# Attention over 1024 tokens: a new order of work within a head pair, and pairs of small row maxima in one bank

### Which function is being tuned?

```python
qkv = jnp.einsum('bsd,dthe->bsthe', h, w_qkv) + b_qkv
q, k, v = (qkv[:, :, 0], qkv[:, :, 1], qkv[:, :, 2])
scores = jnp.einsum('bqhe,bkhe->bhqk', q, k) / jnp.sqrt(jnp.float32(64))
scores = scores - 1000000000.0 * (1.0 - causal)
weights = jax.nn.softmax(scores, axis=-1)
answers = jnp.einsum('bhqk,bkhe->bqhe', weights, v)
x = x + ga * (jnp.einsum('bqhe,hed->bqd', answers, w_out) + b_out)
```

### Which lines change?

ORDER is rearranged: q goes before k; sum stands behind the first two maxima; v is in mid-slot, and out and shift close the slot with nothing of v between; the value products stand in five groups (the two "earlier", 0 and 1, 2 and 3, 4, 5 to 9) in place of nine. The score units are numbered anew, so that other shapes come at each place, and the "earlier" units have 384 and 512 queries instead of 128 and 256. Three pairs of masked maxima, each pair at most 512 wide together, share a bank pair, so there are nine items of maxima for twelve. The maxima of both key halves lie side by side, memory that no maximum writes holds a very low number, and one reduction over the two replaces a maximum and a multiplication by -1/SH; the constants take over the factor. The ring of probability buffers stays at four.

```diff
--- before.py
+++ after.py
@@ -120,7 +120,7 @@
     put("mask_strip", np.where(np.arange(CHUNK)[None, :] - (CHUNK - P) > r[:, None], far, 0.0))
     row = r % DH0
     put("far_rows", np.where((row[None, :] > 0) & (row[None, :] + DH0 > r[:, None]), far, 0.0))
-    put("far_keys", np.where(row[:, None] > 0, row[:, None] + DH0 == r[None, :], SH))
+    put("far_keys", np.where(row[:, None] > 0, row[:, None] + DH0 == r[None, :], -1.0))
     put("near_keys", row[:, None] + 1 == r[None, :])
     put("near_mask", np.where(row[:, None] + 1 > r[None, :DH0], far, 0.0))
     ctx, tot, pad = np.zeros((P, 32)), np.zeros((P, 32)), np.zeros((P, 1))
@@ -338,10 +338,10 @@
 
             link(nc.gpsimd.memset(chip.shift_rows[:], 0.0))
             for s in range(2):
-                link(nc.gpsimd.memset(chip.shift_rows[DH0 * s:DH0 * s + 1, :], SH))
+                link(nc.gpsimd.memset(chip.shift_rows[DH0 * s:DH0 * s + 1, :], -1.0))
 
             pool.wait_ge(loaded_const, 16)
-            nc.gpsimd.tensor_copy(chip.minus_max[:], const(chip, "far_rows").unsqueeze(1).broadcast_to([P, SEQ // P, P]))
+            nc.gpsimd.tensor_copy(chip.query_max[:], const(chip, "far_rows").unsqueeze(1).broadcast_to([P, SEQ // P, P]))
             nc.gpsimd.tensor_copy(chip.ident16[:], const(chip, "ident"))
             nc.gpsimd.tensor_copy(chip.identb[:], const(chip, "ident"))
             nc.gpsimd.tensor_copy(chip.far_keys[:], const(chip, "far_keys"))
@@ -584,8 +584,7 @@
 OUT_TILE, MEAN_TILE, LATE_TILE = 4, 6, 8
 
 
-UNITS = [(0, 0), (0, 1), (1, 1), (4, 1), (2, 1), (1, 0),
-         (3, 1), (6, 1), (5, 1), (7, 1), (3, 0), (2, 0)]
+UNITS = [(0, 0), (0, 1), (1, 1), (4, 1), (6, 1), (3, 0), (5, 1), (2, 1), (7, 1), (2, 0), (1, 0), (3, 1)]
 NU = len(UNITS)
 LAST_UNIT = [max(u for u in range(NU) if UNITS[u][1] == c) for c in range(2)]
 
@@ -599,22 +598,32 @@
 
 
 ORDER = [
-    ("k",), ("q",), ("earlier", 10), ("earlier", 11), ("sum",), ("score", 0), ("score", 1), ("score", 2), ("score", 3), ("values", 0),
-    ("values", 1), ("max", 5, 1), ("score", 4), ("max", 1, 0), ("values", 2), ("max", 7, 0), ("score", 5), ("max", 2, 0), ("values", 3),
-    ("max", 4, 0), ("score", 6), ("max", 6, 0), ("values", 4), ("score", 7), ("max", 0, 0), ("values", 5), ("max", 4, 1), ("score", 8),
-    ("max", 7, 1), ("values", 6), ("score", 9), ("max", 6, 1), ("values", 7), ("score", 10), ("max", 5, 0), ("values", 8), ("values", 9),
-    ("score", 11), ("max", 3, 0), ("v",), ("out",), ("shift",),
+    ("q",), ("k",), ("earlier", 10), ("earlier", 11), ("max", 7, 0), ("score", 0), ("score", 1), ("max", 4, 0), ("sum",), ("score", 2),
+    ("score", 3), ("score", 4), ("values", 0), ("values", 1), ("score", 5), ("max", 3, 0), ("score", 6), ("max", 5, 0), ("values", 2),
+    ("values", 3), ("max", 6, 0), ("v",), ("max", 7, 1), ("score", 7), ("score", 8), ("values", 4), ("max", 4, 1), ("score", 9),
+    ("max", 1, 0), ("values", 5), ("values", 6), ("values", 7), ("values", 8), ("values", 9), ("score", 10), ("max", 0, 0), ("score", 11),
+    ("out",), ("shift",),
 ]
 
 
 ADDS = NU - 2
 PROBS_RING = 4
+
+TOGETHER = {(0, 0): ((0, 0), (2, 0)), (4, 1): ((4, 1), (6, 1)), (1, 0): ((1, 0), (5, 1))}
+
+
+def parts(x):
+
+    for k, c in TOGETHER.get(x[1:], (x[1:],)):
+        yield k, c, min(P * (k + 1) - CHUNK * c, CHUNK)
+
 
 LAST_MAX = [x for x in ORDER if x[0] == "max"][-1]
 LAST_VALUES = [x for x in ORDER if x[0] == "values"][-1]
 assert [x[1] for x in ORDER if x[0] == "score"] == list(range(NU))
 assert [x[1] for x in ORDER if x[0] in ("earlier", "values")] == [*range(ORDER.count(("earlier", NU - 2)) * (NU - 2), NU), *range(NU - 2)]
-assert sorted(x[1:] for x in ORDER if x[0] == "max") == sorted((k, c) for k in range(SEQ // P) for c in range(k // 4 + 1))
+assert sorted((k, c) for x in ORDER if x[0] == "max" for k, c, _ in parts(x)) == sorted((k, c) for k in range(SEQ // P) for c in range(k // 4 + 1))
+assert all(sum(n for _, _, n in parts(x)) <= CHUNK and (len(list(parts(x))) == 1 or all(c == k // 4 for k, c, _ in parts(x))) for x in ORDER if x[0] == "max")
 assert ORDER.index(("v",)) > ORDER.index(("earlier", NU - 1)) and ORDER.index(("shift",)) > ORDER.index(LAST_MAX)
 
 
@@ -682,7 +691,7 @@
 
 def freeing(x):
 
-    return 2 if x[0] == "max" and x[2] == x[1] // 4 else 1
+    return sum(2 if c == k // 4 else 1 for k, c, _ in parts(x)) if x[0] == "max" else 1
 
 
 def turns_of_banks():
@@ -739,7 +748,7 @@
         w1_raw = sb("w1_attn", [P, 5, CH], F32)
         gate_sel_raw = sb("gate_sel_raw", [3 * EXPERTS, EXPERTS * P], F32)
         W_PARTS = 2 * EXPERTS * HT * P // CHUNK
-        maxima = sb("maxima", [P, 2, 2, 8], F32)
+        maxima = sb("maxima", [P, 2, SEQ // P, 2], F32)
         turned = sb("sums_turned", [P, CHUNK], F32)
         compact = sb("compact", [P, 2, CHUNK // 32], F32)
         inverse, normed = (sb(name, [P, 2, CHUNK], F32) for name in ("inverse", "normed"))
@@ -757,13 +766,12 @@
         w_loaded, w_high_ready, w_low_ready = [sem(f"w_loaded{k}") for k in range(2)], sem("w_high_ready0"), sem("w_low_ready0")
         bank_free = [sem(f"bank_free{k}") for k in range(BANKS)]
         high_ready, low_ready = sem("high_ready"), sem("low_ready")
-        max_ready = sem("max_ready")
         mean4_ready = sem("mean4_ready")
         own_centred_ready, own_square_ready, own_turned_ready, own_deviation_ready = (
             sem(w) for w in ("own_centred_ready", "own_square_ready", "own_turned_ready", "own_deviation_ready"))
         own_compact_ready, own_inverse_ready, own_normed_ready, own_h_ready, own_high_ready = (
             sem(w) for w in ("own_compact_ready", "own_inverse_ready", "own_normed_ready", "own_h_ready", "own_high_ready"))
-        minus_ready = sem("minus_ready")
+        query_max_ready = sem("query_max_ready")
         shift_ready = sem("shift_ready")
         score_ready = sem("score_ready")
         probs_ready = sem("probs_ready")
@@ -773,7 +781,7 @@
         compact_ready = sem("compact_ready")
         inverse_ready, normed_ready = sem("inverse_ready"), sem("normed_ready")
         block = ctx.enter_context(nc.Block())
-        minus_max = chip.minus_max
+        query_max = chip.query_max
         turns = turns_of_banks()
 
         def w_part(half, t):
@@ -891,19 +899,20 @@
                         pe.matmul(o, h_high, wv[1], start=False, stop=False)
                         ins = pe.matmul(o, h_low, wv[0], start=False, stop=True)
                 elif x[0] == "max":
-                    _, k, c = x
                     par = nxt % 2
 
                     pe.wait_ge(high_ready, 2 * (nxt + 1))
-                    n = min(P * (k + 1) - CHUNK * c, CHUNK)
-                    first, ins = (pe.matmul(out[:, s, 0:n], q_high[par][rows, k * P:(k + 1) * P], k_high[par][rows, c * CHUNK:c * CHUNK + n],
-                                            start=True, stop=True) for s, rows in enumerate(ROWS0))
+                    at = 0
+                    for k, c, n in parts(x):
+                        first, ins = (pe.matmul(out[:, s, at:at + n], q_high[par][rows, k * P:(k + 1) * P], k_high[par][rows, c * CHUNK:c * CHUNK + n],
+                                                start=True, stop=True) for s, rows in enumerate(ROWS0))
+                        at += n
                     first.then_inc(job_ready, 1)
                 elif x[0] == "shift":
 
-                    pe.wait_ge(minus_ready, nxt + 1)
+                    pe.wait_ge(query_max_ready, nxt + 1)
                     for k in range(SEQ // P):
-                        ins = pe.matmul(out[:, k // 4, (k % 4) * P:(k % 4 + 1) * P], minus_max[:, k, :], chip.identb[:], start=True, stop=True)
+                        ins = pe.matmul(out[:, k // 4, (k % 4) * P:(k % 4 + 1) * P], query_max[:, k, :], chip.identb[:], start=True, stop=True)
                 elif x[0] == "h":
                     _, to, c = x
 
@@ -1159,6 +1168,8 @@
         def _(dve):
             link = Link(dve, dve_chain)
 
+            link(nc.vector.memset(maxima[:], LOWEST))
+
             def own_norm():
 
                 dve.wait_ge(own_deviation_ready, 1)
@@ -1188,25 +1199,23 @@
                     dve.wait_ge(low_ready, 2 * nxt + done + 1)
                     dve.sem_inc(free, 1)
                 elif x[0] == "max":
-                    _, k, c = x
-                    n = min(P * (k + 1) - CHUNK * c, CHUNK)
+                    at = 0
 
                     dve.wait_ge(job_ready, turn.done)
-                    if c == k // 4:
-                        for s in range(2):
-                            nc.vector.tensor_tensor_reduce(masked[turn.bank][:, s, 0:n], src[:, s, 0:n], const(chip, "mask_strip")[:, CHUNK - n:], 1.0, LOWEST,
-                                                           ALU.add, ALU.max, maxima[:, s, c, k:k + 1]).then_inc(free, 1)
-                    else:
-                        nc.vector.tensor_reduce(maxima[:, :, c, k:k + 1].rearrange("p s k -> p (s k)"), src[:], AX_X, ALU.max).then_inc(free, 1)
```

(19 more changed lines are left out.)

### What did one profiled run look like?

One profiled execution on the slowest core, in us unless ns is written; L12 is line 12 of the kernel. 1 busy time (PEld: TensorE's weight loads), 2 busy tenths in 40 slices (PEclk: granted clock), 3 DMA queues, 4 the chain that ended last, 5 costly groups with the idle time before them and its releaser, 6 DMA issues. The chain is left out here.

```text
span 1325.4 us, 25262 instructions; the slowest of 8 cores (1308.4 to 1325.4 us)
## 1 busy us (share of the span) xinstructions
PE 1231.7 (93%) x9681; PEld 517.4 (39%) x9681; DVE 968.3 (73%) x2216; ACT 729.0 (55%) x963; POOL 813.8 (61%) x576
## 2 busy tenths in 40 slices
PE   2499999999999999999999999999999999888897
PEld 2234444444444444444444444444344434211243
DVE  3758888788888678777778777777636877778245
ACT  2165555565555555555555555565466663167686
POOL 1455777756677665667656666555775651895066
PEclk9899999999999999999999999999997888579999
DMA  7000000000000000000000000000000002220000
GB/s 235 25 9 9 9 9 10 17 9 10 9 9 10 17 2 1 2 1 2 1 1 1 1 2 1 1 1 1 2 1 1 1 1 72 64 56 24 1 1 9
DMA packets 11371, 21.22 MB, mean 16 GB/s; under 512 B 1116, under 2 KB 5468, under 8 KB 10996
## 3 DMA queue, kind: packets, MB, share of 16 engines
q1 hardware_dynamic: 7092, 17.51, 4.4%
q10 hardware_dynamic: 4160, 2.10, 0.6%
HBM read 19.34 MB, written 0.26 MB: 15 GB/s over the span
## 5 line engine op out<-in xcount | busy, mean ns | idle before, releaser
L1130 POOL TENSOR_TENSOR total<-total,probs 128x1024 f32<-128x1024 f32 (+2 forms) x320 | 560.0, 1750 | 319.3 <-PE o L870 299.5
L992 ACT ACTIVATE probs<-pair_banks 128x1024 f32<-128x1024 f32 (+2 forms) x320 | 243.0, 770 | 282.3 <-PE pair_banks L859 213.9
L1197 DVE CUSTOM_DVE_ANT_0 masked<-pair_banks,consts_sb 128x128 bf16<-128x128 f32 (+3 forms) x512 | 227.7, 487 | 66.8 <-PE pair_banks L899 66.6
L870 PE MATMUL o<-probs,values 128*64 128x512 f32 (+3 forms) x1280 | 249.2, 485 | 0.0
L1200 DVE TENSOR_REDUCE maxima<-pair_banks 128x2 f32<-128x1024 f32 x128 | 153.9, 1223 | 19.4 <-PE pair_banks L899 15.9
L1633 POOL TENSOR_TENSOR hidden_low<-active,hidden_high 128x512 f16<-128x512 f32 x100 | 116.8, 1174 | 62.6 <-ACT hidden_high L1600 59.4
L899 PE MATMUL pair_banks<-k_high,q_high 64*128 64x512 f16 (+3 forms) x768 | 127.7, 330 | 6.1 <-DVE maxima L1200 2.2
L842 PE MATMUL pair_banks<-q_high,k_high 64*128 64x512 f16 (+3 forms) x768 | 127.2, 328 | 1.8 <-DVE xT L1287 1.1
L846 PE MATMUL pair_banks<-q_low,k_high 64*128 64x512 f16 (+3 forms) x768 | 125.2, 323 | 0.0
L844 PE MATMUL pair_banks<-q_high,k_low 64*128 64x512 f16 (+3 forms) x768 | 125.2, 323 | 0.0
L859 PE MATMUL pair_banks<-shift,shift_rows 64*128 64x512 bf16 (+3 forms) x640 | 100.9, 312 | 0.0
(11 more groups left out here) (337 smaller groups left out, 2362.3 us busy)
## 6 DMA issues: line engine op xcount, KB each, us to landing
w_raw<-in_w SPq DMA_DIRECT2D x16, 256.0 KB, 2.7
mlp_raw<-in_up SPq DMA_DIRECT2D x9, 256.0 KB, 2.7
mlp_raw<-in_down SPq DMA_DIRECT2D x9, 256.0 KB, 2.7
xT<-in_xT SPq DMA_DIRECT2D x1, 2048.0 KB, 20.7
tokens<-in_L_attn_x ACTq DMA_DIRECT2D x3, 512.0 KB, 27.4
w_qkv_raw<-in_w_qkv SPq DMA_DIRECT2D x3, 512.0 KB, 14.0
rope_sb<-in_rope SPq DMA_DIRECT2D x1, 1536.0 KB, 9.3
wmod<-in_wmod SPq DMA_DIRECT2D x1, 768.0 KB, 8.9
```

Of the source, the lines that this page charges most:

```text
L870: pe.matmul(o_psum[DH0 * s:DH0 * (s + 1), c, q0 - c * CHUNK:q0 - c * CHUNK + n], v[i % 2][:, j, s, :], probs_of(i, u)[:, s, :], start=(j = ...
L992: nc.scalar.activation(probs_of(i, u), src[:, :, 0:unit(u)[3]], ACT.Exp, scale=SCALE).then_inc(probs_ready, 1)
L1130: nc.gpsimd.tensor_tensor(acc, acc, probs_of(i, u), ALU.add).then_inc(added, 1)
L1197: nc.vector.tensor_tensor_reduce(masked[turn.bank][:, s, 0:n], src[:, s, 0:n], const(chip, "mask_strip")[:, CHUNK - n:], 1.0, LOWEST, ALU. ...
```

### How fast was the old version?

| | before |
|---|---|
| median of 3 runs | 1329.57 us (1328.77 to 1330.43) |
| the profiled execution | 1327.21 us, slowest core's span 1325.4 us |
| TensorE products (PE) | 1231.7 us, 93% of the span |
| VectorE (DVE) | 968.3 us, 73% |
| GpSimd (POOL) | 813.8 us, 61% |
| ScalarE (ACT) | 729.0 us, 55% |
| granted TensorE clock, by core | 0.955 to 0.979 |

### What was predicted before the run?

TensorE's stream through three PSUM bank pairs was taken as the bound. Savings of 1.5 us per head pair less 0.5 of new waits give 1.0 x 31 = 31 us, shaded to 28: 1302 us, 8 in 10 between 1282 and 1325.

### Did it help?

Run time went up by 2.8%.

| | before | after |
|---|---|---|
| median, same chip | 1329.31 us | 1366.41 us |
| ratio, 95% interval | | 1.0275 [1.0254, 1.0295] |
| slowest core's span in the profiled execution | 1325.4 us | 1365.2 us |
| the 32 head pairs of attention 0, median of the cores | 900.0 us | 933.3 us |
| one head pair, core 7, mean of the 29 inner slots | 28.39 us | 29.50 us |

The change made the kernel 2.75% slower. The fourth row is worked out from the traces: from TensorE's first q or k product in the slot of the first head pair to its first product of the slot that only closes the last pair. 33 of the 37 us are lost there, so the answer lies inside the slot; the other 4 lie outside attention 0 and were not followed up.

The account below looks back on a forecast made before the run.

Parts of the forecast that it names:

- TensorE bounds the stage and its arithmetic stays: In each head pair, TensorE's work through three PSUM bank pairs sets the time, busy 275.67 of 280 us; its arithmetic is unchanged.
- Four groups of value products fewer save 1.0 us per slot: Nine groups of value products per head pair become five; four entries and exits at 0.24 us each save 1.0 us.
- The wait of 0.52 us ahead of the second of q and k goes: Out and shift ahead of q and k let the xT update release its bank, removing the 0.52 us wait at 403.86.
- The merge is covered by out, so nothing is counted: VectorE's merge of the maxima loses a 1.1 us instruction and semaphore trip, but out already covers it: counted as nothing.
- New waits of 0.5 us per slot, at score 7 or a maximum: The sum chain falls among the maximum reductions, so score 7 or max 3 may find its bank held: about 0.5 us.
- The way to the other side: GpSimd starts late and exponentials wait for it, 1345 us: Values 1 about 1.5 us later delays GpSimd's additions; exponentials wait, five units behind four buffers: 0.5 us per slot; slower 0.09.

### Why was the prediction wrong?

The forecast was 1302 us, 28 faster; the kernel took 1366.41 us, 2.75% more (ratio 1.0275 [1.0254, 1.0295]).

**The main cause of the slowdown** is the wait for GpSimd's first addition of a slot. With four buffers the exponential of unit 6 reuses the buffer of unit 2 and waits for its addition; the addition starts only after value products 0 and 1, at 12.5 us of the slot (10.25 before), and lasts 3.45 us (2.82 before), because a VectorE multiplication starts beside it; v, three turns of a bank behind score 6 on TensorE, needs the bank that this exponential reads, and TensorE stands. Medians over the slots of one core, us from the slot's start, and the mean of six slots without background items:

| | the change | multiplication made later | five buffers |
|---|---|---|---|
| addition of unit 2 | 12.49 to 15.94 | 12.49 to 14.85 | 12.49 to 15.95 |
| exponential of unit 6 | 16.02 to 16.83 | 14.93 to 15.74 | 13.78 to 14.59 |
| v starts | 16.89 | 15.97 | 15.97 |
| the plain slot | 28.27 | 27.43 | 27.34 |

It costs 0.92 us in 28 of the 29 inner slots of core 7, about 28 us over the 31 slots by that product. A fifth buffer took attention 0 from 933 to 918 us, and from 925 to 893 us once the second cause was away too: 15 to 32 us of that stage. The 15 is too low as a price of the wait: with the fifth buffer alone TensorE's granted clock fell to 0.50 (1.2 GHz) in five short stretches on most cores, about 8 us by an estimate from cores with two and with five of them. The clock is no rival for the slowdown itself: in attention 0 seven of the changed kernel's eight cores have no such stretch, and six of the eight cores of the kernel before have one.

**The second cause** is that the background items (h, tokens, raw: work for other parts of the network, in 17 of 29 slots) follow v in the list and so moved to mid slot with it. There they take a bank and make VectorE, in order, stand for ScalarE while maxima wait behind. With those items put back ahead of out, attention 0 went from 933 to 925 us with four buffers and from 918 to 893 us with five, of which about 8 are the clock again. With both causes away it took 893 us, 40 less than the change and 7 less than the kernel before; the whole kernel is then level with it, ratio 0.9972 [0.9933, 1.0011]. The kernel before with nothing but the new merge of the maxima took 892 us there. So even the repaired order gives nothing beyond what the merge gives by itself.

**Point by point.**

- *TensorE bounds the stage and its arithmetic stays.* Right: without the gaps a plain slot is 24.3 us before and after.
- *Four groups of value products fewer save 1.0 us per slot.* Right as a price: these gaps went from 2.39 to 1.40 us. Wrong as a gain. A value product uses no turn of a bank and so covers the engines that empty the banks. In the kernel before, six groups for nine alone gave 1371.45 us against 1320.89, 3.8% slower. In the changed kernel 0.44 of it went ahead of max 4 0, whose bank waits for VectorE behind k_low, 0.11 into sum's own entry as an f32 product, and most of the rest into gaps around v and max 4 1: with buffers and background items set right a plain slot takes 27.35 us, against 27.40 before. Zero, not 1.0.
- *The wait of 0.52 us ahead of the second of q and k goes.* It went, but it was worth under 0.05 us per slot. 0.52 us is how long the weight load stood; TensorE's products start 0.41 us apart there, where 0.21 is usual, so 0.20 was lost, and in 6 of the 29 inner slots only:

```profile
403.45 0.38 PE L822 MATMUL pair_banks<-h_low,w_qkv 128*128 128x512 f16 x1
...
403.86 0.39 PE L820 MATMUL pair_banks<-h_high,w_qkv 128*128 128x512 f16 x1
```

  Another wait, behind shift, went as well (0.02 us in plain slots, 0.32 in the mean of the 29), but it belonged to the background items, which cost more in mid slot. One slot's timeline was taken for the mean.
- *The merge is covered by out, so nothing is counted.* Missed by about 9 us. Alone it gave 1310.09 us against 1320.46, ratio 0.993 [0.9914, 0.9945]. In a few slots the two old instructions, held up beside GpSimd, took 2.5 us together and outlasted out; about 1.5 us is a stretch at 1.2 GHz that went with them.
- *New waits of 0.5 us per slot, at score 7 or a maximum.* This is the step that failed. A plain slot saves 1.0 us in its groups and still takes 0.87 us more, so the new waits and gaps are 1.9 us, not 0.5. The one at a maximum was there (0.44, max 4 0); the 0.92 us ahead of v was missed. With an addition of 2.36 us the exponential is done at 15.74, ahead of v's turn; with 3.45 us it is not, and the prediction has no term for the meeting with the multiplication. Nor has it one for the background items in mid slot, though 17 of 29 inner slots hold one.
- *The way to the other side: GpSimd starts late and exponentials wait for it, 1345 us.* This was the mechanism, right in engine and buffer, with half its price per slot (0.5 for 0.92) and too small a chance (0.09). The value products 0 and 1 came 2.2 us later, not 1.5. Its second half was wrong: within the block of five units TensorE never waited (0.00 to 0.01 us between them).

**What the addition meets.** In the changed kernel the first addition and VectorE's multiplication of two f32 tiles in SBUF both start at 490.52; the multiplication takes its usual 1.23 us, and the addition 3.45 instead of 2.36, 1.09 us more. With the multiplication moved away it takes 2.36, and the addition of unit 4, which then meets it, goes from 1.27 to 2.22 us. The Trainium skill says this in SBUF — State Buffer, Who interferes with whom: a VectorE instruction with two SBUF inputs contends with a GpSimd instruction that reads SBUF, and whoever comes first holds the shared pair. The traces agree: the one that is held back, here GpSimd, is longer by nearly the whole length of the other. In one slot of core 7, and in three slots on each of two other cores, the order is the other way round, on core 7 by 0.01 us, and it is VectorE that is held back, 3.43 us for 1.23:

```profile
518.79 7.80 POOL L1139 TENSOR_TENSOR total<-total,probs 128x1024 f32<-128x1024 f32 x4 [7.04 <-PE o L878]
518.80 3.43 DVE L1240 TENSOR_TENSOR normed<-o_raw,inverse 128x1024 f32<-128x1024 f32 x1
```

The addition then takes 2.35 us and the wait ahead of v is gone (0.11 us), but the maxima behind the multiplication come late, TensorE stands 1.49 us for one of them, and the slot takes 29.19 us for 28.27. The same section says that `tensor_reduce` never contends on trn2, and that is the merge: 224 to 231 ns in all 30 of its instances, where the `tensor_scalar` on 16 elements took between 202 and 1118 ns, 1109 as a median.

### What carries over to other kernels?

Before an order of work is changed, follow each ring of buffers once around: for each reuse write down when the slowest reader of the old contents ends, with that reader's duration as it is beside what will now run at the same time. Work that needs no buffer of the contended ring, here the value products, is worth more as filler between items that do need one than its own entry and exit cost; joining it saves a fixed price and takes the cover away. Read a wait of TensorE from the starts of its products and not from the idle time of its weight loads. When an item is moved, look at what is tied to its place, and read waits over all slots and not from one.

### What did the runs show of the hardware that was not expected?

- A GpSimd addition of 1024 f32 a lane takes 2.36 us, and 3.45 when a VectorE product of two SBUF tiles starts with it; VectorE's own time stays at 1.23 us. Where the addition starts 0.01 us ahead, VectorE pays instead: 3.43 us. In the same way VectorE's merge of 16 elements waits up to 0.9 us for GpSimd (202 to 1118 ns), and the same result by one reduction takes 226 ns whatever GpSimd does.
- Passing from f16 products to f32 value products costs TensorE 0.10 us and passing back 0.11 to 0.16 us, in every slot and every kernel here; the sum of probabilities and out, f32 as well, pay 0.10 to 0.11 us going in.
- Two waits on one path are not additive. Removing the first gave 15 us (about 23 without the stretches at 1.2 GHz), the second 8, both 40.
- A wait of TensorE can cost twice. With five buffers, behind a standstill of 1.72 us, its granted clock read 0.50 (1.2 GHz); a slot with such a stretch took 31.6 us, the same slot on a core without one 30.0. Why it fell there and not behind the waits of the changed kernel is not shown.
